# Last stage: TensorE's token blocks without a loop, and the keys' rotated parts added on GpSimd

**Trace summary.** The page is one execution under the profiler, slowest core; times in us unless marked ns, Lnnn a source line. Parts: engine busy times, 40 slices in busy tenths (PEclk is TensorE's granted clock), DMA queues, the critical chain, the costliest instruction groups (busy, mean ns, idle before and its releaser), DMA issues.

```text
span 3015.5 us, 110749 instructions
## 1 busy us (share of the span) xinstructions
PE 2933.3 (97%) x44672; PEld 1934.0 (64%) x44672; DVE 2325.8 (77%) x4219; ACT 2270.7 (75%) x4379; POOL 1109.1 (37%) x1835
## 2 busy tenths in 40 slices
PE   8999999999999999999999999999999999999998
PEld 5455555555555555555477777777777777777776
DVE  8888888888888888888666676666766667666675
ACT  4599999999999999999865666555656566655564
POOL 5311112211111111111245554555545555455554
PEclk9899999999999999999999999999999999999999
DMA  7631111111111111111111110111101111011110
GB/s 232 203 114 40 45 48 48 48 39 50 48 48 38 48 48 48 40 45 48 61 34 38 44 45 27 34 34 44 43 24 35 38 44 44 26 34 35 44 43 6
DMA packets 157367, 154.78 MB, mean 51 GB/s; under 512 B 17794, under 2 KB 130946, under 8 KB 156930
## 3 DMA queue, kind: packets, MB, share of 16 engines
q1 hardware_dynamic: 156930, 148.15, 15.4%
HBM read 89.37 MB, written 58.72 MB: 49 GB/s over the span
## 4 chain that ended last, share of the span: by engine, by line
PE 91%; DVE 3%; ACT 3%; issue 3%; SPq 0%; DMA 0%; POOL 0%; ACTq 0%; POOLq 0%; DVEq 0%
PE banks L1558 26%; PE banks L1494 15%; PE banks L1456 15%; PE banks L1511 15%; PE banks L1573 5%; PE banks L1627 4%; PE banks L1666 4%; PE banks L1592 3%; PE banks L1643 3%; PE banks L1653 1%; ACT masked L978 1%; PE banks L1481 1%; DVE xn L1095 1%; ACT pT L1014 1%; ACT L978 1%
## 5 line engine op out<-in xcount | busy, mean ns | idle before, releaser
L1151 DVE TENSOR_REDUCE pair_max<-banks 128x1 f32<-128x1024 f32 x1024 | 1219.9, 1222 | 145.7 <-PE banks L1456 115.7
L919 ACT ACTIVATE probs<-banks 128x512 f32<-128x512 f32 x2048 | 1158.6, 598 | 64.6 <-PE banks L1494 4.4
L1494 PE MATMUL banks<-q_aug,k_aug 98*32 98x512 bf16 x8192 | 1142.9, 381 | 0.8 <-ACT probs L919 0.4
L1456 PE MATMUL banks<-k_aug,q_aug 96*32 96x512 bf16 x8192 | 819.2, 383 | 5.3 <-ACT v_all L886 3.3
L1511 PE MATMUL banks<-probs,v_cur 128*32 128x256 f32 x8192 | 796.5, 379 | 0.2
L1494 PEld LDWEIGHTS banks<-q_aug,k_aug 98*32 98x32 bf16 x8192 | 391.1, 95 | 197.2 <-ACT probs L919 5.7
L1511 PEld LDWEIGHTS banks<-probs,v_cur 128*32 128x32 f32 x8192 | 366.5, 111 | 166.4 <-ACT acc_sb L900 0.7
L648 POOL TENSOR_SCALAR row_max<-pair_max 128x1 f32<-128x1 f32 x508 | 131.3, 280 | 887.9 <-DVE pair_max L1151 887.9
L1456 PEld LDWEIGHTS banks<-k_aug,q_aug 96*32 96x32 bf16 x8192 | 309.9, 97 | 218.0 <-DVE pair_max L1151 11.6
L1558 PE MATMUL banks<-hnT,w_sb 128*64 128x128 f32 (+1 forms) x5632 | 322.9, 274 | 0.9 <-ACT hnT L1002 0.9
L1558 PEld LDWEIGHTS banks<-hnT,w_sb 128*64 128x64 f32 (+1 forms) x5632 | 307.4, 136 | 25.1 <-ACT hnT L1002 25.1
(11 more groups left out here) (144 smaller groups left out, 4055.5 us busy)
## 6 DMA issues: line engine op xcount, KB each, us to landing
acc_scratch<-acc_sb SPq DMA_DIRECT2D x128, 256.0 KB, 2.4
heads_win<-acc_scratch SPq DMA_DIRECT2D x512, 64.0 KB
q_aug<-q_parts SPq DMA_DIRECT2D x192, 64.0 KB, 2.2
k_aug<-k_parts SPq DMA_DIRECT2D x192, 64.0 KB, 2.2
q_parts<-parts SPq DMA_DIRECT2D x16, 384.0 KB, 3.1
k_parts<-parts SPq DMA_DIRECT2D x16, 384.0 KB, 4.0
x_in<-in_x SPq DMA_DIRECT2D x10, 512.0 KB, 4.7
xT_scratch<-xnT SPq DMA_DIRECT2D x8, 512.0 KB, 5.1
```

Source lines behind the costliest of these rows:

```text
L919: nc.scalar.activation(probs[:, step % PRING, :], banks[:, ring(h, use), :], ACT.Exp, scale=SCALE).then_inc(prob_ready, 1)
L1151: nc.vector.tensor_reduce(pair_max[:, group % 2, q, half:half + 1], banks[:, 4 + 2 * (t % 2):6 + 2 * (t % 2), :], AX.XY, ALU.max).then_inc ...
L1456: last = nc.tensor.matmul(banks[m:m + CT, 4 + t % 4, :], q_aug[0:TERM_ROWS, b, q * P + m:q * P + m + CT], k_aug[0:TERM_ROWS, b, kq * BANK: ...
L1494: last = nc.tensor.matmul(banks[m:m + CT, ring(h, use), :], k_aug[0:AUG, b, kb * P + m:kb * P + m + CT], q_aug[0:AUG, b, qc * CHUNK:(qc + ...
```

**Timings so far.**

| what | value |
|---|---|
| median of 3 runs | 3029.04 us (3026.17 to 3032.94) |
| the profiled execution's own time | 3017.29 us |
| its span | 3015.5 us |
| mean granted TensorE clock | 0.986 |
| busy over the span: TensorE, VectorE, ScalarE, GpSimd | 97%, 77%, 75%, 37% |
| share of the chain that ended last: TensorE, VectorE, ScalarE, issue | 91%, 3%, 3%, 3% |
| 1540 to 1640 us: TensorE, VectorE, GpSimd busy; granted clock | 96.82, 67.12, 51.00 us; 0.98 |
| 1640 to 1740 us | 96.96, 69.23, 55.08 us; 1.00 |
| 2300 to 2400 us | 96.75, 68.06, 53.90 us; 0.98 |
| 2400 to 2500 us | 97.08, 67.39, 50.41 us; 1.00 |

**Computes.**

```python
def _layer(x, wqkv, qs, ksc, wo, lg, lb, w1, b1, w2, b2):   # x: (2, 2048, 256), two layers
    h = shift_token(x)
    q, k, v = split(h @ wqkv)                 # 8 heads of 64
    q = l2norm(q) * qs
    k = l2norm(k) * ksc
    q = q * cos * scale + rotate_half(q) * sin * scale
    k = k * cos / scale + rotate_half(k) * sin / scale
    o = local_attention(q, k, v)              # window of 128, and the one before it
    x = x + o @ wo
    h = layernorm(shift_token(x)) @ w1 + b1
    a, g = split(h)
    return x + (a * gelu(g)) @ w2 + b2
```

**Patch.** TensorE takes its 64 blocks from `written_out`, which yields the same blocks as `items` with plain integers, so that its instructions of all blocks stand in the program one after the other and its waits compare with constants. The increments of `turns_seen`, `exp_seen`, `x1_seen` and `hn_seen`, which no engine waits for, go. `turn_k` moves from VectorE, where it stood behind `scale_o`, to GpSimd, between the power and the scaling. All other engines keep `items`.

```diff
+        def written_out():
+
+            yield 0, 0, True
+            for i in range(NWIN - 1):
+                for k in range(1, ITEMS + 1):
+                    yield i, k, True
+            for k in range(1, ITEMS):
+                yield NWIN - 1, k, k < ITEMS - 1
...
+            def turn_k(i, k):
+
+                b = k % B
+                pool.wait_ge(k_crossed, at(i, k))
+                nc.gpsimd.tensor_tensor(turned[:, b, 1], turned[:, b, 1], crossed[:, b, 1], ALU.add).then_inc(k_added, 1)
+
...
             invert_k(0, 0)
+            turn_k(0, 0)
             scale_k(0, 0)
...
                     invert_k(i, k + 1)
+                    turn_k(i, k + 1)
                     scale_k(i, k + 1)
...
-            def turn_k(i, k):
-
-                b = k % B
-                dve.wait_ge(k_crossed, at(i, k))
-                nc.vector.tensor_tensor(turned[:, b, 1], turned[:, b, 1], crossed[:, b, 1], ALU.add).then_inc(k_added, 1)
-
...
             cross(0, 0, 1, k_crossed)
-            turn_k(0, 0)
             cross(0, 0, 0, q_crossed)
...
                 if more:
-                    turn_k(i, k + 1)
                     cross(i, k + 1, 0, q_crossed)
...
                 pe.wait_ge(k_turned, at(i, k))
-                nc.tensor.sem_inc(turns_seen, 1)
...
                         pe.wait_ge(q_turned, at(i, k, j // 2 + 1, 2))
-                        nc.tensor.sem_inc(turns_seen, 1)
...
                 pe.wait_ge(exp_done, at(i, k, n + 1, 2))
-                nc.tensor.sem_inc(exp_seen, 1)
...
                 pe.wait_ge(x1_ready, at(i, k))
-                nc.tensor.sem_inc(x1_seen, 1)
...
                 pe.wait_ge(hn_ready, at(i, k))
-                nc.tensor.sem_inc(hn_seen, 1)
...
-            for i, k, more in items(nc.tensor):
+            for i, k, more in written_out():
                 for n in range(2):
                     transpose_probs(i, k, n)
```

More of the change, by code:

```diff
@@ L282, in build @@
         qkT_done = sem("qkT_done")
-        turns_seen = sem("turns_seen")
-        x1_seen = sem("x1_seen")
         qT_kept = sem("qT_kept")
@@ L292, in build @@
         exp_done = sem("exp_done")
-        exp_seen = sem("exp_seen")
         rows_added = sem("rows_added")
@@ L309, in build @@
         hn_ready = sem("hn_ready")
-        hn_seen = sem("hn_seen")
         hnT_done = sem("hnT_done")
```

**Outcome.** The kernel now needs 2.6% less time.

The changed kernel takes 2951.34 us (median of 4 runs, 2950.95 to 2951.44) against 3028.05 us before on the same chip: a ratio of 0.9744, 95% interval 0.9727 to 0.9761, or 77 us less.

The account below looks back on a forecast made before the run. TensorE was taken to bound the last stage, idle only at its loop's turns. Gaps of 42 us and 11 us of clock regained, less 5 us for the move, gave -48 us: 2981 us, range 2960 to 3002 us.

Parts of the forecast that it names:

- the turn of TensorE's loop: Last stage: TensorE stands idle about 3 us at each of 14 loop turns, exponentials already there; written out, 53 us return.
- The idle time: TensorE's gaps at 14 loop turns in the last stage, 42.0 us, all regained because other engines' chain is done in time.
- The clock: Half clock on TensorE behind the gaps at loop turns: 7 turns x 1.6 us, 11 us regained.
- The price of one fall: Keys' projection behind a loop turn takes 3.58 us against 1.98 us within an iteration: 1.6 us more at half clock.
- The number of falls: Two of four stretches of 100 us show a lowered granted clock, so it was counted on 7 turns.
- The move of the keys' addition to GpSimd: Scaled keys ready near 2317.2 us, asked for at 2317.15 us: 0.08 us lost in each of 64 blocks, 5 us.
- The durations on GpSimd: In each block's key chain on GpSimd, the addition takes 1.28 us and the scaling 1.04 us.
- Taking the 0.68 us off VectorE: The 0.68 us freed on VectorE by moving the keys' addition lies off the path, so it gains nothing.
- The strongest way to a slower kernel: VectorE's and GpSimd's accesses stretch each other, keys 0.9 us late per block: 58 us lost against 53, 3034 us; slower 0.04.

**Why the prediction missed its range.**

**The main cause of the gain is the turn of TensorE's loop, and it was named rightly.** With the loop written out and nothing else changed the kernel took 2952.79 us, against 2951.34 us with the whole change and about 3026 us before. Each of the 14 turns left TensorE without instructions for about 3 us with its data waiting, 42.0 us in all, and at 10 of them, in the profiled execution, it worked at 1.2 GHz for some time behind the gap.

**The idle time (42 us forecast) was right.** The trace after has none of the 14 waits, and the other engines, which keep their loops, were in time: no TensorE wait took their place at the boundary between windows.

**The clock (11 us forecast) was the step that failed.** It was worth about 31 us: writing out the loop alone brought 72.8 us, less 42.0 us of idle time. The granted clocks say about the same: 0.983 in the median execution of before and 0.994 with the loop written out, which is some 34 us. Three readings were too small.
- The price of one fall was read from one row, the keys' projection at 3.58 instead of 1.98 us. The half clock covers more: at another turn the transposes ahead of it took 1.97 instead of 1.21 us, the projection 3.78 us and the transposes behind it 0.98 instead of 0.60 us, together 2.9 us. Over the ten falls of the profiled execution the mean is 2.2 us: from the third keys' projection to the last it takes 1430.77 us, and 1366.82 us with the loop alone written out, 64 us less, of which 42.0 us are idle time.
- The number of falls was taken from two of four stretches of 100 us, seven turns. The same trace shows a slowed projection at 10 of 14 turns.
- The profiled execution was a lucky one: it took 3017 us where the median was 3028 us. Of 19 executions of the kernel before the fastest, 3011.86 us, had a mean granted clock of 0.988 and the slowest, 3033.03 us, had 0.980. The difference of 0.008 is some 24 us of such a span, about the 21 us between them: the spread of before goes with the clock. With the turns gone the times of four runs lie within 0.5 us of each other.

The Trainium skill, "TensorE: Matmul & The Clock Gate", in "Part 1: The HAM clock gate", gives two levels, 1.2 GHz when idle and 2.4 GHz when busy. The traces agree on the levels: the granted clock was 0.50 behind the gap at 2094 us and 1.00 within the blocks. With 14 idle times of 2.96 us put into the written-out kernel, without any loop turn, it fell to 0.50 in the same way and cost 22.8 us on top of the 41.4 us of idle time.

**The move of the keys' addition to GpSimd (5 us of loss forecast) was sized rightly, and a term beside it was left out.** With the addition moved and TensorE's loop and increments kept, a block took 23.06 us in place of 22.98 us, near the 0.08 us forecast. In that kernel's median, 3022.97 us against 3025.57 us, this does not show, because its executions happened to have a higher granted clock; at equal granted clock they took some 4 us longer. The prediction put at nothing that TensorE no longer increments four semaphores which no engine waits for. Four blocks took 89.97 us with the move and the increments, in a kernel whose loop turned only four times, and 89.46 us in the changed kernel, and writing out the loop alone left a block at 22.97 us. So their removal gave back 0.13 us in each block, about 8 us; no run removed them alone. The four terms are then 42 and 31 us of gain at the turns, 5 us of loss and 8 us of gain: 76 us, where 76.7 us were measured. The durations on GpSimd were right, 1.28 us for the addition. Taking the 0.68 us off VectorE shortened no block, as forecast.

**The strongest way to a slower kernel** was that VectorE and GpSimd stretch each other's operations: it did not show; GpSimd's addition and scaling took 1.28 and 1.04 us, as comparable operations did before.

**Why a turn leaves TensorE idle** was not part of the prediction. When the kernel before issued its products in 128 columns in place of two halves of 64, an iteration had 836 matmul records where it has some 1210; the loop stayed, 13 of its 14 gaps vanished, and the instruction traffic fell to 3.62 MB where executing everything from fresh instructions would take 4.95 MB. With iterations three times as long, each gap was about 4.1 us instead of 3.0 us. The gap thus goes with the length of the iteration in instructions, and the traffic (6.09 MB before, more than the 5.72 MB of its executed instructions) says that a long one is brought in again at every turn. The Trainium skill, "Runtime: NRT & Kernel Launch", section "Instruction fetch mechanics", gives TensorE's instruction memory room for 2048 instructions; by that, as an estimate, 2 x 1210 matmuls and weight loads don't fit and 2 x 836 do. The runs agree: gaps with the first, 13 of 14 gone with the second. The same section says that a taken branch waits for a fetch when its target "isn't in the current 2-page window"; if such a page is one of the section's blocks of 256 instructions, the shorter loop, which goes back over more than six, would have waited at every turn. It did not at 13 of 14, and the measurement decides. What is left open is why one of the 14 turns still had a gap of 3.25 us, and why the gap grew to 4.1 us with the long iteration; neither was tried further.

**What to carry to other kernels.**

Read a gap on the engine that sets the end as two prices: the idle time, and the slow work behind it. For TensorE take the second from all rows behind the gap, until durations are normal again, and over all gaps, not from one row. Where the profiled execution is faster than the median of the timed runs, look at what varies between runs before taking its losses as typical. Read a term of a few us from the length of a block in the traces, or from executions at equal granted clock, when the times spread by 20 us. In these runs a loop on TensorE showed no idle time at 13 of 14 turns with 836 matmuls and their weight loads in an iteration, and cost some 3 us at every turn, with a fall of the clock at most of them, with some 1210. Where the limit lies between the two was not measured. A loop with such turns is worth writing out, or its iteration worth shortening.

**What the hardware showed that was not expected.**

The idle time at a turn grew with the iteration, 3.0 us for one window of tokens and 4.1 us for three, and vanished at 13 of 14 turns when the iteration had 836 matmul records in place of 1210, although the turn itself stayed. Idle times of nearly the same length, 2.7 to 3.25 us, brought a fall of the clock at 10 turns and none at four, within one execution. Semaphore increments in TensorE's program that no engine waits for were not free, it seems: with the addition on GpSimd, blocks without them were 0.13 us shorter, of some 23 us.
